# A third PSUM bank for the projections, and ScalarE's newest tap moved to the front of its slot

## The edit

`p_proj` has three banks instead of two and `p_t` two instead of three. Tile `m` of pass `i` goes to bank `(i * TILES + m) % 3`, and PE waits for tap 0 of three tiles before. A small job waits until the job two before it was taken. From slot 2 on, ScalarE issues the newest tap first in its slot, then the exponentials due from the slot before, then copies and the rest, and `early_heads` always come after them. GpSimd subtracts for all heads of the slot first and then masks them, and does some of the heads a slot earlier (`n + 2` in place of `n + 1`). The layer norm's application on GpSimd is spread over slots 28, 29 and 30 instead of 28 and 29. In the expert phase, the bank `p_t[2]` becomes `p_proj[2]`.

```diff
-        p_proj = [ps("p_proj0"), ps("p_proj1")]
+        p_proj = [ps("p_proj0"), ps("p_proj1"), ps("p_proj2")]
-        p_t = [ps("p_t0"), ps("p_t1"), ps("p_t2")]
+        p_t = [ps("p_t0"), ps("p_t1")]
...
         def wait_bank(eng, name, i):
-            k = place(name, i) - len(p_t)
-            if k >= 0:
-                wait_taken(eng, jobs_of(i)[k], i)
-            elif i != 0:
-                wait_taken(eng, jobs_of(i - 1)[k], i - 1)
-            elif JOBS_AHEAD + k >= 0:
-                eng.wait_ge(s_tdone["dve"], JOBS_AHEAD + k + 1)
+            k = place(name, i)
+            if k >= 2:
+                wait_taken(eng, jobs_of(i)[k - 2], i)
+            else:
+                eng.wait_ge(s_tdone["dve"], taken_before("dve", i) + (k - 1))
...
+        def proj_bank(i, m):
+            return p_proj[(i * TILES + m) % len(p_proj)]
...
             def project(i, m):
-                if not (i == 0 and m < 2):
-                    pe.wait_ge(s_tap0, i * TILES + m - 1)
+                if i * TILES + m >= len(p_proj):
+                    pe.wait_ge(s_tap0, i * TILES + m + 1 - len(p_proj))
...
             # ScalarE
             def one_pass(i):
                 first = i == 0
                 for n in range(SLOTS):
-                    for head in last_heads(n, i) + (early_heads(n, i) if n % QH == 0 else []):
+                    if n >= XT:
+                        newest_tap(i, seq(n), n)
+                    for head in last_heads(n, i):
                         decays(*head)
                     if n == 3:
                         softplus(i)
...
                     if n < XT:
                         newest_tap(i, 2 * n)
-                    newest_tap(i, seq(n), n)
-                    for head in early_heads(n, i) if n % QH else []:
+                    if n < XT:
+                        newest_tap(i, seq(n), n)
+                    for head in early_heads(n, i):
                         decays(*head)
...
             # GpSimd
             def exponents_at(n, i):
                 now = [head for head in exp_heads(n, i) if head[1] % QH == 0]
-                soon = [head for head in exp_heads(n + 1, i) if head[1] % QH]
+                soon = [head for head in exp_heads(n + 1, i) if head[1] % QH == 1]
+                soon += [head for head in exp_heads(n + 2, i) if head[1] % QH > 1]
                 for head in now + soon:
-                    decay_exponents(*head)
+                    exponent(*head)
+                for head in now + soon:
+                    causal(*head)
...
-                    if n in (28, 29):
-                        norm_apply(i + 1, i, (0, 1) if n == 28 else (2, 3))
+                    if n in (28, 29, 30):
+                        norm_apply(i + 1, i, {28: (0,), 29: (1,), 30: (2, 3)}[n])
```

More of the change, by code:

```diff
@@ L191, in expert_programs @@
     p_up, p_dn = home["p_up"], home["p_dn"]
-    p_x, p_gt = home["p_t"][0:2]
+    p_x, p_gt = home["p_t"]
     f_small, f_bu, f_wgt = sem("f_small"), sem("f_bu"), sem("f_wgt")
@@ L690, in bank @@
             ahead = jobs_before(i)
-            return (ahead + place(name, i)) % len(p_t)
+            return (ahead + place(name, i)) % 2
         def jobs_of(i):
@@ L750, in exp_heads @@
         def exp_heads(n, i):
-            return exp_heads(0, i + 1) if n == SLOTS else last_heads(n, i) + early_heads(n, i)
+            return exp_heads(n - SLOTS, i + 1) if n >= SLOTS else last_heads(n, i) + early_heads(n, i)
         def quad_at(n, i):
@@ L794, in mamba_block @@
         home = {"w_hi": w_hi, "w_lo": w_lo, "xh_hi": xh_hi, "xh_lo": xh_lo, "x_in": u_in, "ident": ident, "mhalf": mhalf,
-                "bc": bc, "xT": xT, "b_tok": b_tok, "x_pad": x_pad, "p_up": p_proj,
-                "p_dn": [[p_g[0], p_g[1]], [p_t[2], p_y]], "p_t": p_t}
+                "bc": bc, "xT": xT, "b_tok": b_tok, "x_pad": x_pad, "p_up": p_proj[0:2],
+                "p_dn": [[p_g[0], p_g[1]], [p_proj[2], p_y]], "p_t": p_t}
         on_sync, on_tensor, on_scalar, on_gpsimd, on_vector = expert_programs(nc, sb, sem, home, x1_dram, b_up, b_down, w_gate, out)
@@ L937, in project @@
                     cols = slice(m * P, (m + 1) * P)
-                    r = split3(p_proj[m % 2][:], w_hi[:, k, cols], w_lo[:, k, cols], xh_hi[:, k], xh_lo[:, k], k, k == KT - 1)
+                    r = split3(proj_bank(i, m)[:], w_hi[:, k, cols], w_lo[:, k, cols], xh_hi[:, k], xh_lo[:, k], k, k == KT - 1)
                 r.then_inc(s_proj, 1)
@@ L1207, in newest_tap @@
                 act.wait_ge(s_proj, i * TILES + m + 1)
-                nc.scalar.activation(dst, p_proj[m % 2][:], ACT.Identity, bias=cb[:, m:m + 1],
+                nc.scalar.activation(dst, proj_bank(i, m)[:], ACT.Identity, bias=cb[:, m:m + 1],
                                      scale=cw[:, m, TAPS - 1:TAPS]).then_inc(s_tap3, 1)
@@ L1373, in _, with decay_view, exponent @@
             pool.wait_ge(s_init, 4)
-            def decay_exponents(i, g):
+            def decay_view(g):
+                return decay[:, g % NL].rearrange("p (c l) -> p c l", c=NBC)
+            def exponent(i, g):
                 if g % 2 == 0:
@@ L1383, in decay_exponents, with causal @@
                     pool.wait_ge(s_y, i * NQUAD + g // QUAD - 1)
-                v = decay[:, g % NL].rearrange("p (c l) -> p c l", c=NBC)
                 row = cs_rows[:, (i * PIECES + g // 2) % RING, g % 2].rearrange("p (c l) -> p c l", c=NBC)
-                pool.tensor_tensor(v, row, cs_tok[:, i % 2, :, g].unsqueeze(2).broadcast_to([P, NBC, P]),
+                pool.tensor_tensor(decay_view(g), row, cs_tok[:, i % 2, :, g].unsqueeze(2).broadcast_to([P, NBC, P]),
                                    ALU.subtract).then_inc(s_sub, 1)
+            def causal(i, g):
                 pool.wait_ge(s_sub, i * SLOTS + g + 1)
                 pool.sem_inc(s_held, 1)
-                pool.affine_select(out=v, in_=v, compare_op=ALU.is_ge, fill=-1e30, base=0,
+                pool.affine_select(out=decay_view(g), in_=decay_view(g), compare_op=ALU.is_ge, fill=-1e30, base=0,
                                    pattern=[[0, NBC], [1, P]], channel_multiplier=-1).then_inc(s_mask, 1)
@@ L1615, in taps @@
                 d3 = dst.rearrange("p (b t) -> p b t", b=2)
-                src = p_proj[m % 2][:].rearrange("p (b t) -> p b t", b=2)
+                src = proj_bank(i, m)[:].rearrange("p (b t) -> p b t", b=2)
                 before, done = {2: (s_tap3, s_tap2), 1: (s_tap2, s_tap1), 0: (s_tap1, s_tap0)}[w]
```

## The program it belongs to

```python
def mixer(u):                                   # 32 heads, state 64, head size 8, chunks of 128
    xBC, z, A_log = split(u @ W_in.T, [4352, 4608])
    A = -softplus(A_log)
    conv = conv_b + sum(pad(xBC)[:, w:w + L] * conv_w[:, w] for w in range(4))
    x, B, C = split(silu(conv), [256, 2304])
    Y_diag = einsum(C, B, exp(segsum(A)), x)    # inside a chunk; segsum is masked above the diagonal
    Y = Y_diag + Y_off + D * x                  # Y_off: from the state left by the chunk before
    yg = Y * silu(z + z_bias)
    return (yg * rsqrt(mean(yg * yg) + 1e-5) * rms_w) @ W_out.T

x = x + layernorm(mixer(layernorm(x)))
h0, h1 = gelu(xn @ W0a.T + b0a), relu(xn @ W1a.T + b1a)          # xn = layernorm(x)
ffn = where(argmax(xn @ Wg.T) == 0, h0 @ W0b.T + b0b, h1 @ W1b.T + b1b)
x = x + layernorm(ffn)
```

## Baseline

| what | value |
|---|---|
| time, median of 3 runs | 1264.39 us (1260.36 to 1264.71) |
| time of the profiled execution | 1262.04 us |
| its span in the trace | 1260.2 us |
| mean granted TensorE clock | 0.976 |
| PE matmul busy | 1071.9 us (85%) |
| DVE busy | 1020.0 us (81%) |
| ACT busy | 784.0 us (62%) |
| POOL busy | 743.0 us (59%) |

### Its profile

The page is one execution under the profiler, slowest core; times in us unless marked ns, Lnnn a source line. Parts: engine busy times, 40 slices in busy tenths (PEclk is TensorE's granted clock), DMA queues, the critical chain, the costliest instruction groups (busy, mean ns, idle before and its releaser), DMA issues.

```text
span 1260.2 us, 24759 instructions
## 1 busy us (share of the span) xinstructions
PE 1071.9 (85%) x9264; PEld 841.8 (67%) x9264; DVE 1020.0 (81%) x1889; ACT 784.0 (62%) x1166; POOL 743.0 (59%) x800
## 2 busy tenths in 40 slices
PE   3798889888888888888888888888888789999996
PEld 3566666666666666666666666666666568899995
DVE  7888889888988898789878988889888754776564
ACT  3576676666666666667667666666676662554452
POOL 1167446754685559455936593659365826667765
PEclk9899999999999999899999999999999888999998
DMA  5222123222321332123212221223222431113111
GB/s 206 78 85 68 68 87 109 68 68 95 117 68 54 104 108 80 55 95 102 85 51 96 100 84 62 101 85 104 72 86 70 137 91 35 50 51 89 62 35 50
DMA packets 53415, 104.29 MB, mean 83 GB/s; under 512 B 4656, under 2 KB 35760, under 8 KB 52784
## 3 DMA queue, kind: packets, MB, share of 16 engines
q1 hardware_dynamic: 53296, 102.71, 24.4%
HBM read 93.78 MB, written 8.91 MB: 81 GB/s over the span
## 4 chain that ended last, share of the span: by engine, by line
PE 29%; ACT 23%; POOL 20%; DVE 14%; issue 10%; DMA 2%; POOLq 0%; SPq 0%; ACTq 0%; DVEq 0%
PE p_proj L913 7%; POOL decay L1386 7%; ACT bc L1217 6%; PE p_proj L269 6%; DVE bc L1619 6%; ACT bc L1208 5%; POOL decay L1390 4%; PE p_g L269 3%; POOL u_norm L1446 3%; PE p_g L990 3%; ACT L1217 2%; ACT L1244 2%; PE p_t L269 2%; POOL u_norm L1455 2%; ACT b_tok L1247 2%
## 5 line engine op out<-in xcount | busy, mean ns | idle before, releaser
L1619 DVE SCALAR_TENSOR_TENSOR bc<-p_proj,cw,bc 128x510 f32<-128x510 f32 (+2 forms) x768 | 561.0, 740 | 120.4 <-ACT bc L1208 113.8
L1386 POOL TENSOR_TENSOR decay<-cs_rows,cs_tok 128x512 f32<-128x512 f32 x256 | 269.7, 1054 | 208.8 <-PE p_y L1006 165.0
L1208 ACT ACTIVATE bc<-p_proj,cb,cw 128x512 f32<-128x512 f32 x256 | 197.5, 771 | 157.9 <-PE p_proj L913 157.9
L913 PE MATMUL p_proj<-xh_hi,w_hi 128*128 128x512 f32 x544 | 244.0, 449 | 59.2 <-DVE bc L1619 42.5
L1244 ACT ACTIVATE decay<-decay 128x512 f32<-128x512 f32 x256 | 158.8, 627 | 146.5 <-POOL decay L1390 144.9
L913 PE MATMUL p_proj<-xh_hi,w_lo 128*128 128x512 f32 x544 | 217.6, 400 | 0.0
L913 PE MATMUL p_proj<-xh_lo,w_hi 128*128 128x512 f32 x544 | 217.4, 400 | 0.0
L1390 POOL TENSOR_SCALAR_AFFINE_SELECT decay<-decay 128x512 f32<-128x512 f32 x256 | 164.5, 642 | 59.6 <-POOL decay L1386 59.6
L1625 DVE TENSOR_TENSOR decay<-p_g,decay 128x512 f32<-128x512 f32 x256 | 174.2, 681 | 12.9 <-PE p_g L990 12.8
L913 PEld LDWEIGHTS p_proj<-xh_hi,w_hi 128*128 128x128 f32 x544 | 103.7, 191 | 121.0 <-DVE bc L1619 69.7
L990 PEld LDWEIGHTS p_g<-bc 64*128 64x128 f32 x2048 | 128.4, 191 | 79.1 <-issue 78.8
(11 more groups left out here) (168 smaller groups left out, 2042.1 us busy)
## 6 DMA issues: line engine op xcount, KB each, us to landing
cs_rows<-sums SPq DMA_DIRECT2D x128, 512.0 KB, 3.7
bc<-w_tiles SPq DMA_DIRECT2D x4, 1088.0 KB, 8.5
x_in<-u SPq DMA_DIRECT2D x8, 512.0 KB, 5.2
z_raw<-u SPq DMA_DIRECT2D x8, 512.0 KB, 4.0
x_dram<-u_norm SPq DMA_DIRECT2D x8, 512.0 KB, 3.3
x_in<-x_dram SPq DMA_DIRECT2D x8, 512.0 KB, 4.3
bc<-x_dram SPq DMA_DIRECT2D x8, 512.0 KB, 4.9
out<-bc SPq DMA_DIRECT2D x7, 512.0 KB, 3.2
```

Of the source, the lines that this page charges most:

```text
L913: r = nc.tensor.matmul(out, x, y, start=(k == 0 and m == 0), stop=(last and m == 2))
L1208: nc.scalar.activation(dst, p_proj[m % 2][:], ACT.Identity, bias=cb[:, m:m + 1], scale=cw[:, m, TAPS - 1:TAPS]).then_inc(s_tap3, 1)
L1386: pool.tensor_tensor(v, row, cs_tok[:, i % 2, :, g].unsqueeze(2).broadcast_to([P, NBC, P]), ALU.subtract).then_inc(s_sub, 1)
L1619: nc.vector.scalar_tensor_tensor(out=d3[:, :, shift:], in0=src[:, :, :SEQ - shift], scalar=cw[:, m, w:w + 1], in1=d3[:, :, shift:], op0=AL ...
```

## On the chip

New time over old: 1.1171, so slower.

| | before | changed |
|---|---|---|
| median | 1263.97 us (4 runs, 1260.36 to 1264.71) | 1411.25 us (4 runs, 1410.21 to 1411.89) |
| ratio, 95% interval | | 1.1171 [1.1148, 1.1193] |
| span of the profiled run | 1260.2 us | 1408.4 us |
| mean granted TensorE clock | 0.976 | 0.929 |
| PE matmul busy | 1071.9 us (85%) | 1111.4 us (79%) |

The prediction was 1235 us in a range of 1203 to 1262 us. The 147 us came from the mixer passes: they lengthened by 18.4 us each. The squares of slot 16 began 125.2 us apart from pass to pass before (448.03 and 573.24 us) and 143.6 us now (506.98 and 650.53).

What follows compares the result with a forecast made beforehand. The prediction took the mixer passes as bound by a loop between PE, DVE and ScalarE, none saturated. 4.8 + 1.5 - 2.5 = 3.8 us a pass, 30 us over eight passes, off 1264.4 gave 1235 us, range 1203 to 1262.

Steps and rivals of the forecast that it cites:

- The third bank takes that bank wait away: Mixer passes: PE no longer waits for the last tap of the bank it wants to overwrite, winning 4.8 us a pass.
- The upper limit that it set: Mixer passes: no more can be won than the 15.8 us a pass that DVE idles for ScalarE's newest tap.
- The tap ahead of exponentials: ScalarE's slot: the tap precedes one or two 627 ns exponentials and their waits for GpSimd, winning 1.5 us a pass.
- Small jobs: They keep two banks, their ScalarE copies follow the tap, and PE needs one in-slot twice an octet: 2.5 us a pass lost.
- The way to the other side: PE stands at small jobs, 2 us more per octet, 8 against 6.3 us a pass: 1280 us; slower by over 0.5%: 0.14.
- The expert phase stays: The expert phase, some 220 us at the kernel's end, stays as it is.

## Looking back

### Why the prediction was wrong

The prediction was a gain of 3.8 us a pass: 4.8 from the third bank, 1.5 from the tap ahead of the exponentials, less 2.5 for small jobs. Measured was a loss of 18.4 us a pass. The step that failed is the 2.5 us: the copies behind the tap alone cost 17.6 us a pass (140.4 us between the changed kernel and the same with the copies put back ahead of the tap, 1270.83 us).

The main cause of the 147.3 us (1263.97 to 1411.25) is one copy on ScalarE. In slots 4, 12, 20 and 28 of a pass, PE needs `b_tok`, ScalarE's copy of a small job's result, for the chunk states in that same slot, and the next projection stands behind them in PE's program. With the tap in front, the copy waits for the slot's projection, then for a 0.78 us tap, a 1.28 us table load and a 0.63 us exponential. PE waited 3.48 us in each of 31 places, 107.9 us in all, where the kernel before waited 25.2 us in 22 places, 20.9 us of it in slot 4, which alone had waits of 3 us (seven of them). Putting that copy alone back ahead of the tap took the changed kernel to 1283.16 us; putting the tap first in those four slots alone took the kernel before to 1370.61 us.

- **"The third bank takes that bank wait away", worth 4.8 us a pass.** Right on the wait, wrong on the worth and on its sign. The waits for projection banks did go (PE's for tap 0 of `bc`: 42.5 us to 2.5), but exchanging the banks alone, which also takes a bank from the small jobs, made the kernel slower, 1280.92 us from 1263.47, 2.2 us a pass. PE only came sooner to the next wait in its order: for the mixing before the scores, 60.2 us from 27.9, and for a job bank at the z and A projections. The prediction counted the removal of one wait as a gain without asking what the engine waits for next. How the 17 us divide was not tried. (The upper limit that it set, DVE's idle time by pass, is 51.0 / 3.2 = 15.9 us and not 15.8; nothing hangs on it.)
- **The tap ahead of exponentials, 1.5 us a pass.** About right, as far as it can be told apart. ScalarE's wait for GpSimd did fall, 57.9 to 2.8 us in 400 us. With the tap ahead of exponentials but behind the copies, banks and GpSimd as changed, the kernel took 1270.83 us, 10.1 us or 1.3 us a pass less than with the banks alone; GpSimd's regrouping is in that number and was not tried alone. Much of ScalarE's wait only moved: in that kernel it waited 253.7 us for projections between 60 and 1000 us, from 148.1, and DVE waited 97.8 us for the tap, from 111.0. The kernel was still 0.56% over the kernel before.
- **Small jobs, 2.5 us a pass lost.** This is the term that failed and decided: 2.5 us forecast, 17.6 measured for the copies alone. It named the right place (PE needs a copy inside the slot) and was an estimate without a row. It could be had from durations already in the trace: tap 0.77 + table load 1.28 + exponential 0.64 + copy 0.58 = 3.27 us from the projection's end to the copy's, four times a pass, 13 us; less the 3.1 us a pass that the kernel before already waited there (25.2 / 8), 10 us. The trace of the changed kernel shows 3.45 us between the same ends in one slot. I named no table load there at all.
- **The way to the other side.** It was the right mechanism, PE standing in order at ScalarE's late copies, with about 2 us more in each of four octets and 1280 us in the end. The wait alone grew by 10.3 us a pass (107.9 - 25.2 us over eight passes), 2.6 us in each octet. I also had no term for the clock: after one wait of 3.45 us the granted clock is 0.50 (1.2 GHz), where it was 1.00 before, and PE's busy time over the kernel grew by 39.5 us (1071.9 to 1111.4), 4.9 us a pass. The Trainium skill, TensorE: Matmul & The Clock Gate, section "HAM oscillation — how this bites in real kernels", describes such an alternation, wait and slow restart, in another kernel, there behind waits for DMA. Here the trace agrees, behind a wait for ScalarE: 0.50 from 557.5 to 561.0 us, and the chunk states' matmuls have a median of 417 ns (mean 358); once the copy came before the table load and the waits were 1.54 us, it was 273 ns (mean 277).
- **The expert phase stays.** Right, as far as the trace shows: from the first of GpSimd's choices between the experts (`b_tok<-x_pad,first_wins`) to the end of the span it is 201.9 us in both (from 1058.3 us before, from 1206.5 us after), and the up projection's first matmuls take 416 ns before and 420 ns after.

ScalarE's order and not the number of banks made the loss. With ScalarE's new order alone, on the old banks, the time was 1416.42 us, so the third bank and GpSimd's regrouping together gave back some 5 us of it at most; the intervals of the two ratios overlap (1.1183 to 1.1232 and 1.1148 to 1.1193). The parts do not add up by themselves: on the old order the banks cost 17 us.

### What to carry to other kernels

Before an instruction is moved to the front of an in-order engine's slot, look at what it waits for and at everything that then stands behind it: for each, who needs it, and in the same slot or later. A result that another in-order engine needs in the same slot goes ahead of anything that waits for that engine's own last work, or the two engines take turns where they ran side by side. And sum the path in full, table loads included; a wait of 3.5 us on PE cost 4.1 us here (128.1 us over 31 places), one of 1.5 us 0.8 us (26.1 us over 31), both against the kernel with that copy in front of the tap, where 7.3 us of these waits were left.

### What the runs showed that I had not expected

- Short and long waits of PE do not cost in proportion. Putting the copy into `b_tok` behind the tap but ahead of the table load cut 31 waits from 3.48 to 1.54 us (60.2 us) and gave 101.9 us, since PE's busy time fell by 43.6 us too (1111.4 to 1067.8).
- A third bank for the busiest stream, at the price of one for the small jobs, slowed the kernel by 1.4% although it removed the bank wait nearly wholly; the granted clock fell from 0.976 to 0.946 and PE's busy time grew by 16.6 us. A 3.27 us wait at the scores, with scores of 1.83 us behind it in place of 1.16, shows the kind of place.
